# A recommendation tower: other tables picked whole, weights loaded behind the first stores, fewer gathers

### Which function is being tuned?

```python
e = jnp.stack([tbl_0[ids[:, 0]], ..., tbl_26[ids[:, 26]]], axis=1)   # 2048 x 27 x 128
interactions = jnp.einsum('bfd,bgd->bfg', e, e).reshape(B, F * F)
z = jnp.concatenate([bottom, interactions[:, TRIL_IDX]], axis=1)     # below the diagonal
h = jnp.concatenate([z, bottom], axis=1)                             # 607 columns
h = jnp.maximum(h @ W_top1 + b_top1, 0.0)
h = jnp.maximum(h @ W_top2 + b_top2, 0.0)
y = h @ W_top3
```

### What does the change do?

Tables 0 to 2, in place of 7 to 9, are multiplied whole in step 0, and the loading places and the order of the splits follow from that. Of layer 1's weights, three loads move on SyncE's queue behind the stores and reads of step 0's two tiles, and VectorE's splits of them go between one-hots of step 1. Only step 4 gathers an 18th row; steps 2, 3 and 5 pick that table. TensorE does 24 transposes of the identity up front. In the last step a layer 1 block moves ahead of some transposes, and the last sum is two matmuls in place of two VectorE passes and a matmul.

```diff
-GATHERED_TOO = range(2, 6)
+GATHERED_TOO = range(4, 5)
...
-STAGE = [0, 1, 2, 3, 4, 5, 0, 3, 4, 5]
-
-WHOLE = range(7, NP)
+STAGE = [3, 4, 5, 0, 1, 2, 0, 1, 2, 0]
+
+WHOLE = range(0, 3)
+SPLIT_ORDER = [*range(len(WHOLE), NP), *WHOLE]
+SPLITS = {n: place + 1 for place, n in enumerate(SPLIT_ORDER)}
+
+WARM_UP = 24
...
-        return (p[:4] + a[:2] + p[4:6] + a[2:4] + p[6:9] + a[4:] + p[9:] + b[:1] + prods_of(t)
+        return (p[:4] + a[:2] + p[4:6] + a[2:3] + p[6:8] + a[3:4] + p[8:9] + a[4:] + p[9:] + b[:1] + prods_of(t)
...
-    return (first + l1[:1] + b[:2] + l1[1:2] + b[2:] + prods_of(t + 1) + l1[2:] + [("last", 0, 0)] + h2(s - 1)
+    return (first + l1[:1] + b[:2] + l1[1:3] + b[2:] + prods_of(t + 1) + l1[3:] + [("last", 0, 0)] + h2(s - 1)
...
             sp.dma_start(w1_staged[0], w_bottom[0, :, :]).then_inc(w1_loaded[0], 16)
             sp.dma_start(w1_staged[1], w_bottom[1, :, :]).then_inc(w1_loaded[1], 16)
-            for c in range(CHUNKS):
+
+            def load_w1_pairs(c):
                 if c == 0:
                     sp.wait_ge(w1_added, 1)
                 else:
                     sp.wait_ge(w1_split, c)
                 sp.dma_start(w1_staged[(c + 1) % 2][0:PAIRS_PER_CHUNK, :], w_pairs[c, :, :]
                              ).then_inc(w1_loaded[(c + 1) % 2], 16)
...
                     if unit < LAST_UNIT:
                         for c in range(CHUNKS):
                             read_scratch(sp, tile, c, pairs_loaded)
+                        if unit == 0:
+                            for c in (0, 1) if t == 0 else (2,):
+                                load_w1_pairs(c)
...
-            high_half(0)
+            high_half(SPLIT_ORDER[0])
             for g in FIRST_PIDS[:3]:
-                load_pids(g)
-            high_half(1)
-            for g in FIRST_PIDS[3:]:
                 load_pids(g)
...
-                        if item[:2] == ("pick", 0) and item[2] + 2 < NP:
-                            high_half(item[2] + 2)
+                        if item[:2] == ("pick", 0) and item[2] + 1 < NP:
+                            high_half(SPLIT_ORDER[item[2] + 1])
+                        if item == ("pick", 0, 0):
+                            for g in FIRST_PIDS[3:]:
+                                load_pids(g)
...
-            ahead = ONEHOT_RING - PICK_CHUNKS
-            make_onehots(0, 0)
-            make_onehots(0, 1, range(ahead))
-            low_half(0)
-            low_half(1)
-            for n in range(1, NP):
-                make_onehots(0, n, range(ahead if n == 1 else 0, PICK_CHUNKS))
-                if n + 1 not in WHOLE and n + 1 < NP:
-                    low_half(n + 1)
+            for n in range(NP):
+                if n not in WHOLE:
+                    low_half(n)
+                make_onehots(0, n)
             for n in WHOLE:
                 low_half(n)
-            make_step_onehots(1, 0, AHEAD)
-            split_w1()
+            make_step_onehots(1, 0, 1)
+            split_w1([0])
+            make_step_onehots(1, 1, AHEAD)
+            split_w1([1])
+            make_step_onehots(1, AHEAD, AHEAD + 1)
+            split_w1([2])
+            make_step_onehots(1, AHEAD + 1, AHEAD + 2)
+            split_w1([3])
             for s in range(1, STEPS):
-                make_step_onehots(s, AHEAD, NP)
+                make_step_onehots(s, AHEAD + (2 if s == 1 else 0), NP)
...
-            weigh(LAST_UNIT)
...
+                elif s == LAST_UNIT:
+                    for c in range(NC2):
+                        pe.wait_ge(shared_free, PLACE["h2", s, c] + 1)
+                        last = nc.tensor.matmul(bank[0:1, 0:UNIT], w3_sb[:, c:c + 1], hid2[:, c, :],
+                                                start=(c == 0), stop=(c == NC2 - 1))
...
+            for _ in range(WARM_UP):
+                nc.tensor.transpose(turned[0][:, 0, :], ident[:, :], ident[:, :])
```

More of the change, by code:

```diff
@@ L272, in build, with wait_table @@
         y_stored = sem("y_stored")
+        def wait_table(queue, n):
+            loads = sum(STAGE[m] == STAGE[n] for m in range(n + 1))
+            queue.wait_ge(table_loaded[STAGE[n]], 16 * len(PARTS) * loads)
         PAIR_LOADS = UNIT_TILES * CHUNKS * READS_PER_CHUNK
@@ L334, in _ @@
                     ).then_inc(gathered[q % ROW_SLOTS], 16)
+            pool.wait_ge(prods_free, ALL_TILES * USES)
             pool.wait_ge(pairs_loaded, LAST_UNIT * (16 * PAIR_LOADS))
             pool.wait_ge(x1_split, LAST_UNIT)
-            pool.wait_ge(prods_free, ALL_TILES * USES)
             write_scratch(pool, ALL_TILES - 1, range(2, QUADS), last_written_pool)
@@ L357, in _ @@
             for n in range(STAGES, NP):
-                sp.wait_ge(low_ready, STAGE[n] + 1)
+                sp.wait_ge(low_ready, max(SPLITS[m] for m in range(n) if STAGE[m] == STAGE[n]))
                 load_table(n)
@@ L378, in _ @@
                     tile = unit * UNIT_TILES + t
-                    if unit > 0:
+                    if unit > 0 and t == 0:
                         sp.wait_ge(pairs_loaded, unit * (16 * PAIR_LOADS))
@@ L420, in high_half @@
             def high_half(n):
-                act.wait_ge(table_loaded[STAGE[n]], 16 * len(PARTS) * (n // STAGES + 1))
+                wait_table(act, n)
                 nc.scalar.copy(halves[0:PICK_PART, n, :, 0, :], staged[STAGE[n]][0:PICK_PART, :, :]
@@ L465, in copy_products @@
                 if u == 0 and tile == 0:
-                    act.wait_ge(low_ready, max(n for n in range(NP) if STAGE[n] < per_place) + 1)
+                    act.wait_ge(low_ready, max(SPLITS[n] for n in range(NP) if STAGE[n] < per_place))
                 elif u == 0:
@@ L514, in low_half @@
             def low_half(n):
-                dve.wait_ge(high_ready, n + 1)
+                dve.wait_ge(high_ready, SPLITS[n])
                 nc.vector.tensor_tensor(halves[0:PICK_PART, n, :, 1, :], staged[STAGE[n]][0:PICK_PART, :, :],
@@ L518, in low_half, with split_w1 @@
                                         ).then_inc(low_ready, 1)
-            def split_w1():
-                for c in range(KC1):
+            def split_w1(chunks):
+                for c in chunks:
                     used = slice(0, DIM if c == 0 else PAIRS_PER_CHUNK)
@@ L638, in pick @@
                 if whole:
[L639 to L643, removed]
+                    wait_table(pe, n)
+                elif s == 0 or s == 1 and n in WHOLE:
+                    pe.wait_ge(low_ready, SPLITS[n])
                 for c in range(PICK_CHUNKS):
```

### What did one profiled run look like?

How to read it: one execution, slowest core, us unless ns; L and a number is a source line. 1 busy time by engine, 2 the same in 40 slices (tenths; PEclk the granted TensorE clock), 3 DMA queues, 4 the chain that set the end, 5 groups by cost and what they waited for, 6 DMA issues and landing times.

```text
span 392.1 us, 8027 instructions
## 1 busy us (share of the span) xinstructions
PE 365.6 (93%) x3048; PEld 356.0 (91%) x3048; DVE 231.3 (59%) x715; ACT 160.0 (41%) x287; POOL 271.2 (69%) x291
## 2 busy tenths in 40 slices
PE   0988995699999999999999999999999999999986
PEld 0867895699999999999999999999999999999875
DVE  5799964596727664458538754648548663760120
ACT  2445241343344344434353444435443434435522
POOL 4777777777777777777777777777777777774020
PEclk9999998599999999999999999999999999999999
DMA  7997445464634434352635244453536354431220
GB/s 197 278 256 184 107 110 172 107 151 95 151 81 122 105 117 103 87 141 76 152 73 146 81 133 101 105 124 85 132 77 150 84 137 95 116 76 54 53 57 0
DMA packets 50153, 45.79 MB, mean 117 GB/s; under 512 B 30651, under 2 KB 42064, under 8 KB 50116
## 3 DMA queue, kind: packets, MB, share of 16 engines
q0 software_dynamic: 9088, 18.62, 19.9%
q1 hardware_dynamic: 29124, 16.18, 15.6%
q10 hardware_dynamic: 11904, 10.49, 11.2%
HBM read 39.27 MB, written 5.98 MB: 115 GB/s over the span
## 4 chain that ended last, share of the span: by engine, by line
PE 85%; DMA 5%; POOL 4%; DVE 2%; issue 2%; ACT 1%; SPq 1%
PE shared L651 31%; PE prods L734 25%; PE shared L663 10%; PE shared L685 7%; PE turned L718 7%; POOL rows L331 4%; PE shared L647 3%; DMA rows<-in_tbl,gids 2%; PE prods L663 1%; DVE onehot L589 1%; DMA hid<-in_w_pairs 1%; DMA gids<-in_gather_ids 1%; PE shared L707 1%; DMA scratch<-products 1%; SPq L288 1%
## 5 line engine op out<-in xcount | busy, mean ns | idle before, releaser
L331 POOL DMA_INDIRECT rows<-in_tbl,gids x280 | 267.9, 957 | 88.9 <-issue 82.9
L589 DVE TENSOR_SCALAR onehot<-pids,row_id 125x256 fp32r<-125x256 int32 x560 | 173.2, 381 | 97.4 <-PE shared L651 92.3
L651 PE MATMUL shared<-onehot,halves 125*128 125x256 f32 x1168 | 161.5, 292 | 12.4 <-DVE halves L516 9.7
L651 PEld LDWEIGHTS shared<-onehot,halves 125*128 125x128 f32 x1168 | 147.6, 194 | 14.6 <-issue 10.6
L734 PEld LDWEIGHTS prods<-features 128*108 128x108 f32 x1024 | 102.6, 179 | 10.2 <-ACT products L472 7.9
L734 PE MATMUL prods<-features 128*108 128x108 f32 x1024 | 103.9, 262 | 8.5 <-ACT products L472 7.5
L472 ACT COPY products<-prods 108x864 f32<-108x864 f32 x64 | 56.1, 879 | 59.9 <-PE prods L734 50.7
L438 ACT COPY features<-shared 128x256 f32<-128x256 f32 x76 | 28.3, 372 | 104.1 <-PE shared L651 94.5
L663 PE MATMUL shared<-x_half,w_half 128*128 128x256 f32 (+1 forms) x336 | 45.4, 285 | 0.0
L460 ACT COPY features<-turned 128x512 f32<-128x512 f32 (+2 forms) x80 | 41.0, 534 | 4.5 <-issue 2.0
L718 PE MATMUL turned<-ident,rows 128*128 128x128 f32 x280 | 41.1, 273 | 1.4 <-DMA rows<-in_tbl,gids 1.1
(11 more groups left out here) (30 smaller groups left out, 88.0 us busy)
## 6 DMA issues: line engine op xcount, KB each, us to landing
pids<-in_pick_ids ACTq DMA_DIRECT2D x70, 128.0 KB
scratch<-products SPq DMA_DIRECT2D x62, 91.1 KB
rows<-in_tbl,gids POOLq DMA_INDIRECT x280
features<-in_tbl SPq DMA_DIRECT2D x6, 448.0 KB
x<-scratch SPq DMA_DIRECT2D x47, 52.0 KB
products<-in_tbl SPq DMA_DIRECT2D x4, 448.0 KB
x<-in_bottom_t SPq DMA_DIRECT2D x8, 128.0 KB, 3.4
x<-scratch SPq DMA_DIRECT2D x47, 6.5 KB
```

The source lines that it names most:

```text
L331: pool.indirect_dma_start(rows[:, q % ROW_SLOTS, j * DIM:(j + 1) * DIM], None, tables[f][:, :], bass.IndirectOffsetOnAxis(ap=gids[:, s, t ...
L589: nc.vector.tensor_scalar(onehot[0:PICK_PART, w % ONEHOT_RING, :], ids[0:PICK_PART, :], row_id[0:PICK_PART, c:c + 1], None, ALU.is_equal). ...
L651: last = nc.tensor.matmul(dst, halves[0:PICK_PART, n, c, half, :], onehot[0:PICK_PART, (g * PICK_CHUNKS + c) % ONEHOT_RING, :], start=(hal ...
```

### How fast was the old version?

| | |
|---|---|
| median of 3 runs | 393.94 us (393.84 to 394.86) |
| profiled execution: time, span | 394.0 us, 392.1 us |
| TensorE matmul busy | 365.6 us (93%) |
| TensorE busy in 100 to 340 us | 240.0 of 240 us |
| TensorE busy in 60 to 70 us, granted clock | 4.23 us, 0.82 |
| TensorE busy in 70 to 80 us, granted clock | 8.27 us, 0.66 |
| VectorE busy, ScalarE busy | 231.3 us, 160.0 us |
| gathers on GpSimd | 280, 957 ns each, 0.30 us between them |

### What happened to the run time?

Slower: a run takes 1.2% more time than it did.

The changed kernel took 399.60 us (median of 4 runs, 399.44 to 399.93); beside it the kernel before took 394.40 us. The ratio is 1.0123, with a 95% interval of 1.0082 to 1.0163: 1.2% slower, clear of the noise. (The time of the kernel before differs a little from place to place, 393.9 to 394.4 us, because it is the median of more or fewer runs.) The forecast was 399.0 us, in a range of 391.0 to 402.5.

The account below looks back on a forecast made before the run. TensorE, without a gap from 100 us, was taken as the bound. Terms -9.5 (second tile's products), -2 (step 0), +13 (up to step 1's products), +5 (picks), -1.2 (end) gave +5 us: 399.0 us, range 391.0 to 402.5.

Parts of the forecast that it names:

- step 0 up to the second tile's products: Start of step 0: beginning with whole tables spares the first pick its split; VectorE still paces the step, so 2 us won.
- those products: Second tile's product blocks in step 0: storing before the weight loads removes the idle time and slow half, 9.5 us.
- from them to the products of step 1: Second tile's products to step 1's: 26 us where it was 14, 12 us given back, perhaps 1 more by the clock.
- steps 1 to 6, three more picks: Steps 2, 3 and 5 each pick one table more, 1.9 us each, less 0.25 for two transposes: 5 us more.
- the end: End of the kernel: a VectorE pass of the last sum and a layer 1 block filling a wait save about 1.2 us.
- TensorE as the bound: From 100 us on TensorE has no gap, so the end moves with its early losses and any work added to it.
- The new stall, before pick 6 of step 1: Step 1: one-hots wait for the last weight load's split, 15 us after the products; TensorE stalls about 9 us.
- a layer 1 block that fills a wait: At the end: this block fills a wait, part of the about 1.2 us saved there.

### Why was the prediction right?

A "pick" is the lookup in one 1000-row table by matmuls with one-hots; "products" are the four blocks of dot products of a tile; a "split" is VectorE's making of a high and a low half, here of layer 1's weights.

The main cause: the change removed a stall of TensorE (worth 10.1 us with its slow matmuls), made another of about the same size (12.6 us lost), and added three picks (4.9 us) to an engine that sets the end. Forecast was 399.0 us, measured 399.6. With the last weight split alone moved behind the one-hots the kernel took 392.4 us; with the gathers alone put back, 395.1; with both, 388.9, and the kernel before 394.2 beside them. So the misplaced split accounts for about 7 us of that and the picks for about 4.5, and without both the rest of the change is a gain of 1.25%. With the weight loads and splits alone put back the kernel took 397.9 us, so their move as it was done shows no gain. What the other parts give (the other whole tables, the 24 transposes up front, the end) was not tried part by part.

The span grew by 5.6 us (392.1 to 397.7). Term by term, from TensorE's start times in the two traces:

| term | forecast, us | measured, us |
|---|---|---|
| step 0 up to the second tile's products | -2 | 59.54 - 61.03 = -1.5 |
| those products (16.3 long before, 6.2 after) | -9.5 | -10.1 |
| from them to the products of step 1 (13.8 before, 26.4 after) | +13 | +12.6 |
| steps 1 to 6, three more picks | +5 | 5.9 - 1.0 = +4.9 |
| the end | -1.2 | 5.6 - 5.9 = -0.3 |

The five misses, each under 1 us, point both ways and nearly cancel; that the total came out within 0.6 us is in part luck.

TensorE as the bound: right. It is busy for 240.0 of 240 us between 100 and 340 us in both kernels, and time won early arrives at the end: 6.9 us of earlier products gave a span 6.9 us shorter when only the split was moved.

The stores ahead of the weight loads, which let the second tile's products run in one piece: right, and slightly under-sized. The forecast's own rows give 7.50 us of idle time and 5.63 - 3.20 = 2.4 us of slow matmuls, 9.9 and not 9.5.

The new stall, before pick 6 of step 1, whose one-hots wait for the split of the last weight load: right in its place and its sum, less so in its parts. From the products to the first matmul of pick 6 it took 80.25 - 65.79 = 14.5 us, forecast 15: the reads were issued sooner than forecast (8.8 us after the products, not 10.1) and the load took longer to land (3.9 us, not 3). The visible wait is 6.0 us, not 9, because picks 4 and 5 were themselves late: VectorE waited for the earlier two loads also (pick 4 waited 1.71 us for its one-hots), and both ran partly at a lower clock. From pick 6 to the products it then took 12.0 us. The forecast had 10 for it; its 15 and 10 make 25, and its 26 holds one more that it does not name. Here the clock shows: VectorE's last one-hot was ready at 89.62, and TensorE was done with the picks 2.1 us later; with the last split alone moved it was done 0.55 us after it (84.76 against 84.20). The windows of the kernel after give the granted clock (stretch, length, five engines' busy us with instructions, clock, DMA share, GB/s; the engines are TensorE's matmuls and weight loads, VectorE, ScalarE, GpSimd):

```profile
70.00:80.00 10.00, 4.21 (x27) 3.98 (x26) 4.21 (x12) 1.91 (x4) 7.72 (x8) 0.84 0.53 136
80.00:100.00 20.00, 19.24 (x151) 19.10 (x152) 17.07 (x58) 6.34 (x11) 15.13 (x16) 0.85 0.34 80
```

In finer windows of the same trace the clock was 0.50, which is the level of 1.2 GHz, from pick 6's first matmuls to 85.0 us, and 1.00 again from 86.5. With the split moved it was 1.00 in all of this. After 6.04 us of idle time, pick 6 took 3.75 us in the chain of waits, where a pick in the full-clock stretch takes 1.92. The Trainium skill, page "TensorE: Matmul & The Clock Gate", section "What's actually happening", knows only two levels, 1.2 GHz and 2.4 GHz. The trace agrees, with 3.75 / 1.92 = 1.95.

The three picks: right, 4.9 us in the two traces, 4.65 with the gathers put back. The six gathers they replaced freed GpSimd, which was not the bound: its last gather began at 351.85 after, against 357.26 before, and nothing came of it. Behind step 0, TensorE waited for rows only when the last split was moved and all 280 gathers were back, 2.1 us.

The start, where starting with whole tables was to win something: 1.5 where I took 2, but that is one trace of each kernel. In the three other runs with the same step 0 (the last split moved, the gathers put back, both) the second tile's products began at 60.39, 61.94 and 60.11, against 59.54 with the change and 61.03 before, so a gain here is not clear of the spread between executions. The first pick did start earlier (7.33 against 9.74), but the third then waited. ScalarE's list puts the split of the fourth table ahead of the copy of the first pick, and that table landed at 15.5; the chain of waits after:

```profile
5.09 10.43 DMA products<-in_tbl
15.52 0.02 issue
15.54 0.34 ACT halves L434
...
16.95 0.38 ACT features L450
17.34 0.04 issue
17.38 5.41 PE shared L657 x16
```

That third pick also ran slowly, 5.41 us where a whole table took 3.46 in the kernel before: after its wait the granted clock was 0.62 from 17.3 to 19.0 us and 0.50 from 19.0 to 21.0.

The step that failed is in the end: "a layer 1 block that fills a wait". It filled none. The chain of waits of the kernel before:

```profile
355.97 3.04 PE prods L734 x32
359.01 1.45 PE shared L663 x12
360.46 0.88 PE turned L718 x8
361.34 1.45 PE shared L663 x12
...
363.29 1.30 ACT features L460 x3
...
364.63 6.33 PE prods L734 x64
```

and after:

```profile
361.87 3.04 PE prods L749 x32
364.91 1.45 PE shared L673 x12
366.36 0.88 PE turned L733 x8
367.24 2.89 PE shared L673 x24
...
370.62 1.31 ACT features L472 x3
...
371.97 6.34 PE prods L749 x64
```

The last transposes and ScalarE's copies of them come behind the block in both, and TensorE's idle time before the products is the same, 0.33 and 0.35 us. So one block more (2.89 against 1.45) put the last products off by 1.44 us: 7.06 us after the previous ones, against 5.62. Behind them TensorE has one block less to do, and the chain of waits goes through the last tile's store, read and split until the last layer 1 matmuls: layer 2 began 12.9 us after the products, against 14.0, which gave 1.1 back. The last sum by TensorE saved 0.7 us (5.0 against 5.7 from the start of layer 2 to the end of the chain). From the first products of the last step to the end of the span it took 39.8 us before, and 39.4 to 39.5 with the change, with the last split moved and with the gathers put back. How the 0.3 us is made up is read from the two traces; the block alone was not tried. (With the last split moved and all gathers back, TensorE waited 1.1 us for the last tile's rows behind the block, so there it did lie in a wait.)

### What carries over to other kernels?

When a load moves behind a store and a read, follow what consumes it: an engine that waits in order for that load holds back everything behind it in its list, so the consumer must move as well; here one moved call did that, worth 7 us. Before work is shifted from one engine to another, look at what would end the wait after the present bound is gone: GpSimd issued gathers almost without a pause (0.30 us between them), yet trading six of them for three picks cost 4.9 us, since the picks landed on the engine that had no gap. In an engine's list, a block "moved into a wait" fills it only if what ends the wait does not itself come after the block.

### What had not been expected of the hardware

A stall of TensorE cost more than its idle time, but not by a fixed amount. In the changed kernel the 6.0 us wait before pick 6 was followed by a pick at half pace (3.75 us against 1.92), and TensorE was done 2.1 us after VectorE's last one-hot, where with the last split moved it was done 0.55 us after it: some 1.5 us more. With the gathers put back, a wait of 6.64 us was also followed by a slow pick (3.54 us; clock 0.50 from 83 to 86 us, 1.00 from 87), yet TensorE was done 93.42 - 92.52 = 0.9 us after the last one-hot, only 0.35 us more. The low clock stayed hidden in part, because VectorE's pace (9.93 us for 32 one-hots, 2.48 us for a pick) was slower than TensorE's at full clock (1.92 us for a pick and 0.44 for four transposes).
